# Bias products moved, absolute sums shared anew, and every input laid out in DRAM in the order of its transfers

## The chip, the cores and the metric

The kernel runs on all eight cores of one Trainium2 chip as one program. The time is that of the slowest core, in device microseconds (us). Four sequences of 512 rows are split so that each core owns 256 rows; no core talks to another. Every execution starts with all inputs in DRAM and ends when the last rows of the result have landed there.

## What is computed

The reference is a two-layer graph attention over a context, added to `x`, and then a feed-forward block with quantised weights and activations:

```python
x = x + _L0_xattn_ref(ctx_512, _layernorm(x, axis=-1), W0, a_self0, a_neigh0, b0, W1, a_self1, a_neigh1, b1)
x = x + _L0_ffn_ref(_layernorm(x, axis=-1), L0_ffn_W1, L0_ffn_W2)
...
def gat_layer(x, adj, W, a_self, a_neigh, b):
    feat = jnp.einsum('nf,hfo->hno', x, W)
    e = attn_self[:, :, None] + attn_neigh[:, None, :]
    e = jax.nn.leaky_relu(e, LRELU_ALPHA)
    e = e + MASK_VAL * (1.0 - adj)[None, :, :]        # MASK_VAL = -1e10
    alpha = jax.nn.softmax(e, axis=-1)
    return jax.nn.elu(out + b)
...
def _weight_quant(w):                                  # ternary weights
    scale = 1.0 / jnp.clip(jnp.mean(jnp.abs(w)), 1e-05)
    wq = jnp.clip(jnp.round(w * scale), -1.0, 1.0) / scale
...
h = jax.nn.silu(_bitlinear(x, W1))                     # 512 -> 2048
return _bitlinear(h, W2)                               # 2048 -> 512
```

## The kernel before

The "adjacency" is a normalised row of `x` times a mask value of ten thousand million, so a row attends to its largest element alone unless two elements nearly tie. The kernel finds the largest element of each row, turns that into a 0/1 selection, multiplies selections (two hops, two layers) and applies the two weight matrices `w0` and `w1` to the selected context. A verdict at the end proves that this was allowed; otherwise a general branch, never taken here, computes it in full.

Each engine runs one hand-written list of calls, in that order: `sync_program`, `gpsimd_program`, `tensor_program`, `scalar_program`, `vector_program`. Semaphores tie the lists together. The stages, by the names that the rest uses:

- **Loads** (SyncE, in one queue): four row blocks of `x`, the packed context, `w0`, then the first feed-forward weight (`ff1`, 4 MB, seven pieces of 512 KB and two of 256 KB), `w1` (two pieces of 512 KB) after the fourth piece of `ff1`, and `ff2` like `ff1`. The bias row `b1` (2 KB) goes by ScalarE's queue.
- **Selection**: `largest` on VectorE, `mark_not_top` on ScalarE, `turn_rows` on TensorE, `first_hop` on VectorE, `join_hops`, `both_hops`, `select_ctx`, `gat_first`, then `exp_first` (ScalarE) and `elu_first` (VectorE), four chunks each.
- **Second layer**: for each of the two tiles of 128 owned rows, `bias_second(t)` puts ones times the bias into a PSUM bank and `gat_second(t)` accumulates four products onto it. Then `exp_second`, `elu_second`, `add_attention`, `centre` and `round_x`.
- **Weight scale**: the mean of the absolute weights needs a sum over all pieces of `ff1` (`sum_pieces(0, n)`), then over `ff2` (`sum_pieces(1, n)`). The table `SUMS` says which of the two engines, VectorE or ScalarE, sums which piece. `weight_total(i)` on TensorE adds the partitions once every piece is summed, `weight_scale(i)` gives the scale.
- **Rounding and products**: `round_pieces` and `clip_block` make ternary `ff1` weights, `hidden(t)` multiplies, `silus` and `hidden_max` follow; `round_h`, `turn_h` and `copy_hT` make the second operand; the pieces of `ff2` are rounded and clipped in the order `PROJECT`, and `project` multiplies them as they come ready. `result` writes the sum, in one store for tile 0 and two half stores for tile 1.
- **keep_clock(n)** is n products on a bank whose content nobody reads; they do nothing but keep TensorE busy.

```python
for j in range(4):
    load(0, j)
for n in range(2):
    sp.dma_start(w1[:, 2 * n:2 * n + 2], A["w1"][:, 2 * n:2 * n + 2]).then_inc(w1_in[n], 16)
for j in range(4, len(LOADS)):
    load(0, j)
```

## Time and profile before

| what | us |
|---|---|
| median of the runs shown | 71.92 (71.2 to 73.94) |
| the profiled execution, whole | 70.84 |
| its slowest core's span | 68.9 (core 1) |
| spans of the eight cores | 65.9 to 68.9 |
| busy on core 1 | TensorE 51.6, VectorE 46.8, ScalarE 42.3, GpSimd 16.7 |
| time outside the span | 1.94 (70.84 - 68.9) |

Every core runs the same list on other data, and its loads share the memory with the other cores', so the eight cores meet the same instruction at different times. The times of a core are counted from its own first instruction.

### The profile page before, as it was taken

The numbers are of one execution on the slowest core, as the hardware profiler recorded it, in microseconds if no ns is written. First come the engines' busy times: TensorE is split into PE (matmuls) and PEld (weight loads), VectorE is DVE, ScalarE is ACT, GpSimd is POOL, SyncE is SP. The second block draws the span as 40 slices with busy tenths as digits, with TensorE's granted clock in tenths as the row PEclk, the third lists the DMA queues.
The fourth block names the chain that finished last, engine by engine and source line by source line (L and its number), as shares of the span: only waits on it lengthen the run. The fifth ranks groups of instructions, "written<-read, shape, count | busy, mean of one in ns | idle before, by whom it ended". The sixth has DMA issues, their size and how long they took to land.

```text
span 68.9 us, 792 instructions; the slowest of 8 cores (65.9 to 68.9 us)
## 1 busy us (share of the span) xinstructions
PE 51.6 (75%) x218; PEld 23.5 (34%) x218; DVE 46.8 (68%) x98; ACT 42.3 (61%) x73; POOL 16.7 (24%) x39
## 2 busy tenths in 40 slices
PE   0799988885099999706998725999995659999700
PEld 0333456571044443203233212334651613344200
DVE  3145635979910049998999999959997298990620
ACT  0817488688700097999997599364879399950000
POOL 4200050003000000378896001591605400000000
PEclk9999999999856999998569998569999975799999
DMA  0698999999899999999998300000000000000062
GB/s 0 153 288 232 315 308 276 316 288 205 302 414 369 230 349 326 293 345 314 328 320 324 123 5 0 0 0 0 0 0 0 0 0 0 0 10 0 14 221 89
DMA packets 4185, 11.63 MB, mean 169 GB/s; under 512 B 465, under 2 KB 721, under 8 KB 4178
## 3 DMA queue, kind: packets, MB, share of 16 engines
q1 hardware_dynamic: 4032, 11.42, 53.9%
q10 hardware_dynamic: 146, 0.13, 0.6%
q8 instruction: 3, 0.05, 0.3%
q14 instruction: 4, 0.03, 0.2%
HBM read 11.02 MB, written 0.52 MB: 168 GB/s over the span
## 4 chain that ended last, share of the span: by engine, by line
PE 44%; DMA 19%; DVE 11%; ACT 10%; SPq 7%; issue 3%; DVEq 1%; ACTq 0%
DMA w<-in_w 19%; PE bank_pair L750 14%; PE bank L772 13%; PE bank L711 8%; PE bank_pair L671 4%; DVE w_sums L971 4%; ACT w2q L852 4%; SPq L560 3%; ACT hqT L896 3%; PE bank L671 3%; SPq L564 2%; ACT hidden L890 2%; PE bank_pair L760 1%; PE bank L731 1%; DVE x_after_attention L987 1%
## 5 line engine op out<-in xcount | busy, mean ns | idle before, releaser
L971 DVE TENSOR_REDUCE w_sums<-ff_raw 128x1 f32<-128x1024 f32 (+1 forms) x10 | 10.8, 1101 | 0.4 <-DMA ff_raw<-in_ff 0.4
L711 PE MATMUL bank<-w,hT 128*128 128x512 f32 x16 | 8.6, 698 | 2.6 <-DMA w<-in_w 2.6
L750 PE MATMUL bank_pair<-w1q,xqT 128*128 128x512 bf16 x32 | 9.5, 458 | 1.2 <-ACT xqT L882 1.0
L671 PE MATMUL bank_pair<-clock_fill 128*128 128x512 bf16 x22 | 8.0, 519 | 2.1 <-DVE clock_fill L1092 2.1
L772 PE MATMUL bank<-w2q,hqT 128*128 128x512 bf16 x32 | 8.8, 438 | 0.8 <-DVE w2q L1033 0.8
L890 ACT ACTIVATE hidden<-bank_pair,x_dequant 128x1024 f32<-128x1024 f32 x4 | 4.5, 1114 | 4.0 <-PE bank_pair L750 3.6
L711 PEld LDWEIGHTS bank<-w,hT 128*128 128x128 f32 x16 | 3.6, 231 | 7.3 <-issue 4.2
L750 PEld LDWEIGHTS bank_pair<-w1q,xqT 128*128 128x128 bf16 x32 | 3.4, 114 | 7.4 <-issue 4.6
L671 PE MATMUL bank<-clock_fill 128*128 128x512 bf16 x24 | 5.8, 379 | 0.0
L772 PEld LDWEIGHTS bank<-w2q,hqT 128*128 128x128 bf16 x32 | 3.4, 108 | 5.8 <-issue 2.3
L1038 DVE TENSOR_REDUCE h_block_max<-hidden 128x1 f32<-128x1024 f32 x4 | 4.8, 1209 | 0.8 <-ACT hidden L890 0.8
L983 DVE SCALAR_TENSOR_TENSOR gat_out<-elu_exp_second,bank 128x512 f32<-128x512 f32 x2 | 1.4, 682 | 5.7 <-ACT elu_exp_second L872 5.7
L872 ACT ACTIVATE elu_exp_second<-bank,neg_one 128x512 f32<-128x512 f32 x2 | 1.4, 688 | 6.2 <-PE bank L711 6.2
L859 ACT ACTIVATE w2q<-ff_raw,w_scale 128x1024 int16<-128x1024 f32 x4 | 4.5, 1143 | 1.1 <-DVE w_scale L1011 1.1
L822 ACT ACTIVATE not_largest<-x_rows,top 128x512 f16<-128x512 f32 x4 | 2.9, 722 | 3.2 <-DVE top L956 3.1
L956 DVE MAX8 top<-x_rows 128x8 f32<-128x512 f32 x4 | 2.8, 692 | 3.1 <-DMA x_rows<-in_x 2.9
L852 ACT ACTIVATE w2q<-ff_raw 128x1024 bf16<-128x1024 f32 (+1 forms) x5 | 4.8, 967 | 0.0
L896 ACT ACTIVATE hqT<-bank_pair 128x1024 bf16<-128x1024 f16 x4 | 4.0, 1015 | 0.8 <-PE bank_pair L760 0.8
L671 PEld LDWEIGHTS bank_pair<-clock_fill 128*128 128x128 bf16 x22 | 2.5, 126 | 5.4 <-issue 3.0
L859 ACT ACTIVATE w1q<-ff_raw,w_scale 128x1024 int16<-128x1024 f32 x4 | 4.3, 1139 | 0.0
L589 POOL TENSOR_SCALAR far<-top 128x1 f32<-128x1 f32 x4 | 1.1, 292 | 11.2 <-DVE x_rounded L1003 11.2
L818 ACT ACT_TABLE_LOAD x2 | 2.6, 1283 | 2.0 <-DVE b_over_ones L1087 2.0
(107 smaller groups left out, 87.6 us busy)
## 6 DMA issues: line engine op xcount, KB each, us to landing
ff_raw<-in_ff SPq DMA_DIRECT2D x14, 512.0 KB, 18.0
x_rows<-in_x SPq DMA_DIRECT2D x4, 256.0 KB, 4.3
w<-in_w SPq DMA_DIRECT2D x2, 512.0 KB, 13.3
ff_raw<-in_ff SPq DMA_DIRECT2D x4, 256.0 KB, 18.0
ctx_b_a<-in_ctx SPq DMA_DIRECT2D x1, 266.0 KB, 5.7
w<-in_w SPq DMA_DIRECT2D x1, 256.0 KB, 6.0
out<-result SPq DMA_DIRECT2D x1, 256.0 KB, 2.5
out<-result SPq DMA_DIRECT2D x1, 128.0 KB, 2.5
```

Of the source, the lines that this page charges most:

```text
L671: nc.tensor.matmul(unused[:, 0:D], fill[:, 0:P], fill[:], start=True, stop=True)
L711: last = nc.tensor.matmul(ps_g[t][:], hT[:, c, t * P:(t + 1) * P], w1[:, c, :], start=False, stop=(c == KD - 1))
L750: last = nc.tensor.matmul(ps_1[f], xqT[:, t, kc, :], w1q[:, f, kc, :], start=(kc == 0), stop=(kc == KD - 1))
L772: last = nc.tensor.matmul(ps_out[t][:], hqT[:, t, kc, :], w2q[:, kc, :], start=(n == 0), stop=(kc == sum(PROJECT[-1]) - 1))
L822: nc.scalar.activation(S[:, t, :], X[:, t, :], ACT.Sign, scale=-1.0, bias=top[:, t, 0:1]).then_inc(not_top, 1)
L852: nc.scalar.activation(halves(wq, i, first, count), halves(raw, i, first, count), ACT.Abs, accum_out=wsums[:, i, n:n + 1]).then_inc(summed ...
L859: nc.scalar.activation(piece(wint, i, j), piece(raw, i, j), ACT.Copy, scale=wscale[:, i:i + 1]).then_inc(rounded[i]["act"], 2)
L890: nc.scalar.activation(hid[:, t, first * D:(first + count) * D], pair[first // 2][:, at:at + count * D], ACT.Silu, scale=xdq[:, t:t + 1]). ...
L896: nc.scalar.activation(hqT[:, t, h:h + HK].rearrange("p c n -> p (c n)"), ps_h[t][:, h * P:(h + HK) * P], ACT.Copy, bias=-ROUND16).then_in ...
L956: nc.vector.max(top[:, t, :], X[:, t, :]).then_inc(top_done, 1)
L971: nc.vector.tensor_reduce(wsums[:, i, n:n + 1], halves(raw, i, first, count), AX.X, ALU.add, apply_absolute_value=True).then_inc(summed[i] ...
L1038: link.add(nc.vector.tensor_reduce(hmx[:, t, n:n + 1], hid[:, t, first * D:(first + count) * D], AX.X, ALU.max, apply_absolute_value=True))
```

## The change

It does seven things.

1. `bias_second(0)` goes from ahead of `turn_rows(0)` to behind `turn_rows(1)`, and `bias_second(1)` to between the two calls of `gat_second`. The row of ones and the bias row change places in their tile, so the load of the bias no longer waits for a fill.
2. `first_hop(0)` goes ahead of `largest(1)` on VectorE.
3. The two pieces of `w1` are loaded behind the second piece of `ff1`, not the fourth.
4. `SUMS` changes: of `ff1`, ScalarE's pieces were 3, 4 and 7 and are now 4, 5 and 7; of `ff2`, piece 5 goes from VectorE to ScalarE. On VectorE, pieces 2 and 3 of `ff1` are summed behind `elu_first`; on ScalarE the sums of 4 and 5 stand behind `exp_second(0)`, and the squares of `w1` ahead of it.
5. Late on ScalarE, the sums of `ff2` all stand ahead of `copy_hT(0)`; on VectorE `closest` goes behind the last sum and `largest_spread` into the projecting loop; on GpSimd `round_h(1)` goes ahead of `spread_factors` and `spread_root`.
6. `keep_clock(3)` twice round `turn_x(1)`, and `keep_clock(4)` ahead of `turn_h(1)`; the third store of the result goes from ScalarE's queue to SyncE's.
7. The host lays `x`, `w1`, `ff1` and `ff2` out so that what one transfer reads is one stretch of DRAM. Before, a transfer of `ff1` read 4 KB from each of 128 rows of 32 KB, one of `x` 2 KB from each of 128 rows of 8 KB. The runs of one partition stay as long as they were.

```diff
+FF_LOADS = [(2 * j, 2) for j in range(7)] + [(14, 1), (15, 1)]
...
-    SUMS = [[("dve", 0, 2), ("dve", 2, 2), ("dve", 4, 2), ("act", 6, 2), ("act", 8, 2), ("dve", 10, 2), ("dve", 12, 2),
+    SUMS = [[("dve", 0, 2), ("dve", 2, 2), ("dve", 4, 2), ("dve", 6, 2), ("act", 8, 2), ("act", 10, 2), ("dve", 12, 2),
...
 def load(i, j):
-    sp.dma_start(halves(raw, i, *LOADS[j]),
-                 halves([A["ff1"], A["ff2"]], i, *LOADS[j])).then_inc(ff_in[i][j], 16)
+    first, count = LOADS[j]
+    block = A["ff1" if i == 0 else "ff2"][first * P * PC // 2:(first + count) * P * PC // 2]
+    sp.dma_start(halves(raw, i, first, count), block.rearrange("(p d) -> p d", p=P)).then_inc(ff_in[i][j], 16)
...
-        for j in range(4):
+        for j in range(2):
             load(0, j)
         for n in range(2):
-            sp.dma_start(w1[:, 2 * n:2 * n + 2], A["w1"][:, 2 * n:2 * n + 2]).then_inc(w1_in[n], 16)
-        for j in range(4, len(LOADS)):
+            sp.dma_start(w1[:, 2 * n:2 * n + 2].rearrange("p c d -> p (c d)"),
+                         A["w1"][n * P:(n + 1) * P, :]).then_inc(w1_in[n], 16)
+        for j in range(2, len(LOADS)):
             load(0, j)
...
-        sp.wait_ge(outr[1], 1)
-        sp.dma_start(out_v[:, 1, 0:D // 2], res[:, 1, 0:D // 2]).then_inc(stored[1], 16)
+        for n in range(2):
+            part = slice(n * D // 2, (n + 1) * D // 2)
+            sp.wait_ge(outr[1], n + 1)
+            sp.dma_start(out_v[:, 1, part], res[:, 1, part]).then_inc(stored[1], 16)
...
-            "x": chunked(rolled(rolled(i["x"][g], 0), 1)).reshape(P, RT * N),
+            "x": rolled(rolled(i["x"][g], 0), 1),
```

TensorE's list from the start to the second layer's products, before. `clock_fill` marks a `keep_clock`, `b_over_ones` the bias products, `not_largest` the turned rows, `first_hop` `join_hops`, and `bank<-w,hT` `gat_second`.

```order
L671 MATMUL bank_pair<-clock_fill 128x512 x9
L705 MATMUL bank<-b_over_ones,ones 128x512 x2
L676 MATMUL bank<-ident,not_largest 128x128 x4
L671 MATMUL bank_pair<-clock_fill 128x512 x3
L676 MATMUL bank<-ident,not_largest 128x128 x4
L671 MATMUL bank_pair<-clock_fill 128x512 x2
L685 MATMUL bank_pair<-first_hop,not_largest 128x256 x16
L694 MATMUL bank<-both_hops,ctx_b_a 128x256 x4
L701 MATMUL bank_pair<-yT,w 128x256 x4
L671 MATMUL bank<-clock_fill 128x512 x2
L711 MATMUL bank<-w,hT 128x512 x8
```


and the same stretch now:

```order
L677 MATMUL bank_pair<-clock_fill 128x512 x9
L682 MATMUL bank<-ident,not_largest 128x128 x4
L677 MATMUL bank_pair<-clock_fill 128x512 x3
L682 MATMUL bank<-ident,not_largest 128x128 x4
L711 MATMUL bank<-ones_over_b,ones 128x512
L677 MATMUL bank_pair<-clock_fill 128x512 x2
L691 MATMUL bank_pair<-first_hop,not_largest 128x256 x16
L700 MATMUL bank<-both_hops,ctx_b_a 128x256 x4
L707 MATMUL bank_pair<-yT,w 128x256 x4
L677 MATMUL bank<-clock_fill 128x512 x2
L717 MATMUL bank<-w,hT 128x512 x4
L711 MATMUL bank<-ones_over_b,ones 128x512
L717 MATMUL bank<-w,hT 128x512 x4
```


Two bias products stood third; one now stands behind the second turning, the other between the two halves of the second layer.

VectorE's list from the first row block to the second layer, before (`top` is `largest`, `w_sums` a sum of a weight piece):

```order
L956 MAX top<-x_rows 128x8 x3
L960 TENSOR_SCALAR first_hop<-bank 128x4x128
L956 MAX top<-x_rows 128x8
L960 TENSOR_SCALAR first_hop<-bank 128x4x128
L965 TENSOR_SCALAR both_hops<-bank_pair 128x256 x2
L971 TENSOR_REDUCE w_sums<-ff_raw 128x1 x3
L1064 TENSOR_REDUCE ctx_sumsq<-ctx_squares 128x4
```


and now:

```order
L963 MAX top<-x_rows 128x8
L967 TENSOR_SCALAR first_hop<-bank 128x4x128
L963 MAX top<-x_rows 128x8 x3
L967 TENSOR_SCALAR first_hop<-bank 128x4x128
L972 TENSOR_SCALAR both_hops<-bank_pair 128x256 x2
L978 TENSOR_REDUCE w_sums<-ff_raw 128x1 x2
L1071 TENSOR_REDUCE ctx_sumsq<-ctx_squares 128x4
```


The turning's result is taken up after the first row block, and two sums, not three, stand ahead of the first `elu_first`. The other two stand further on, between the last `elu_first` and `elu_second(0)`. Before:

```order
L977 TENSOR_SCALAR elu_exp_first<-elu_exp_first 128x256
L978 SCALAR_TENSOR_TENSOR hT<-bank_pair,ctx_b_a,elu_exp_first 128x256
L983 SCALAR_TENSOR_TENSOR gat_out<-elu_exp_second,bank 128x512
L987 SCALAR_TENSOR_TENSOR x_after_attention,x_sum<-gat_out,x_rows 128x512
```


and now, with the two sums ahead of `gat_out`:

```order
L984 TENSOR_SCALAR elu_exp_first<-elu_exp_first 128x256
L985 SCALAR_TENSOR_TENSOR hT<-bank_pair,ctx_b_a,elu_exp_first 128x256
L978 TENSOR_REDUCE w_sums<-ff_raw 128x1 x2
L990 SCALAR_TENSOR_TENSOR gat_out<-elu_exp_second,bank 128x512
L994 SCALAR_TENSOR_TENSOR x_after_attention,x_sum<-gat_out,x_rows 128x512
```


Whoever waits for `elu_second(0)` now also waits for pieces 2 and 3 of `ff1`.

ScalarE's list from the last `silus` into the rounding of `ff2`, before (`hqT` is `copy_hT`):

```order
L890 ACTIVATE hidden<-bank_pair,x_dequant 128x1024 x2
L852 ACTIVATE w2q,w_sums<-ff_raw 128x1024
L896 ACTIVATE hqT<-bank_pair 128x1024 x2
L852 ACTIVATE w2q,w_sums<-ff_raw 128x1024
L852 ACTIVATE w2q,w_sums<-ff_raw 128x512
L859 ACTIVATE w2q<-ff_raw,w_scale 128x1024
L896 ACTIVATE hqT<-bank_pair 128x1024
L859 ACTIVATE w2q<-ff_raw,w_scale 128x1024
```


and now:

```order
L899 ACTIVATE hidden<-bank_pair,x_dequant 128x1024 x2
L861 ACTIVATE w2q,w_sums<-ff_raw 128x1024 x3
L861 ACTIVATE w2q,w_sums<-ff_raw 128x512
L905 ACTIVATE hqT<-bank_pair 128x1024 x2
L868 ACTIVATE w2q<-ff_raw,w_scale 128x1024
L905 ACTIVATE hqT<-bank_pair 128x1024
L868 ACTIVATE w2q<-ff_raw,w_scale 128x1024
L905 ACTIVATE hqT<-bank_pair 128x1024
```


Four sums of `ff2` run in one piece, and the two copies stand behind them, right ahead of the first rounding.

## Rows read from the trace of the kernel before

**Rows 1.** Span and mean granted TensorE clock of three of the eight cores.

```profile
core 1: 68.9 us, clock 0.901
core 2: 68.1 us, clock 0.975
core 6: 67.0 us, clock 0.949
```

**Rows 2.** Chain that ended last, core 1: start us, us, what.

```profile
5.96 13.04 DMA w<-in_w
28.53 2.86 DVE w_sums L971 x3
52.38 1.65 ACT w2q L852 x4
```

**Rows 3.** Core 2, TensorE in time: start us, us, instruction, idle before.

```profile
7.28 3.77 PE L705 MATMUL bank<-b_over_ones,ones 2*128 2x512 f32 x4 [1.17 <-DMA b_over_ones<-in_b]
...
13.91 1.91 PE L685 MATMUL bank_pair<-first_hop,not_largest 128*128 128x256 f16 x16
...
21.23 7.11 PE L711 MATMUL bank<-w,hT 128*128 128x512 f32 x16 [0.26 <-DVE hT L978]
...
32.22 0.36 PE L731 MATMUL bank<-w_sums,ones 128*128 128x9 f32 x2 [2.54 <-DVE w_sums L971]
...
53.09 0.39 PE L731 MATMUL bank<-w_sums,ones 128*128 128x9 f32 x2 [1.51 <-ACT w2q L852]
...
55.18 8.58 PE L772 MATMUL bank<-w2q,hqT 128*128 128x512 bf16 x31 [0.27 <-DVE w2q L1033]
```

**Rows 4.** Core 2, VectorE in time, same columns.

```profile
16.31 3.46 DVE L971 TENSOR_REDUCE w_sums<-ff_raw 128x1 f32<-128x1024 f32 x3
...
25.66 0.69 DVE L983 SCALAR_TENSOR_TENSOR gat_out<-elu_exp_second,bank 128x512 f32<-128x512 f32 x1 [2.41 <-ACT elu_exp_second L872]
...
29.14 2.93 DVE L971 TENSOR_REDUCE w_sums<-ff_raw 128x1 f32<-128x1024 f32 x3
```

**Rows 5.** Core 2, single DMA issues: start, then KB and us to landing.

```profile
4.96 0.56 SPq L560 DMA_DIRECT2D ff_raw<-in_ff  x1
ff_raw<-in_ff SPq DMA_DIRECT2D x1, 512.0 KB, 11.0
...
6.86 0.72 SPq L570 DMA_DIRECT2D w<-in_w  x1
w<-in_w SPq DMA_DIRECT2D x1, 512.0 KB, 15.1
...
9.56 0.64 SPq L560 DMA_DIRECT2D ff_raw<-in_ff  x1
ff_raw<-in_ff SPq DMA_DIRECT2D x1, 256.0 KB, 19.8
```

**Rows 6.** Core 2, ScalarE in time, 47 to 55 us.

```profile
47.50 1.05 ACT L852 ACTIVATE w2q<-ff_raw 128x1024 bf16<-128x1024 f32 x1
...
49.46 1.94 ACT L896 ACTIVATE hqT<-bank_pair 128x1024 bf16<-128x1024 f16 x2 [0.82 <-PE bank_pair L760]
...
51.28 1.06 ACT L852 ACTIVATE w2q<-ff_raw 128x1024 bf16<-128x1024 f32 x1
...
54.17 1.15 ACT L859 ACTIVATE w2q<-ff_raw,w_scale 128x1024 int16<-128x1024 f32 x1 [1.13 <-DVE w_scale L1011]
```

**Rows 7.** Page: granted clock and GB/s in 40 slices, core 1.

```profile
PEclk9999999999856999998569998569999975799999
...
GB/s 0 153 288 232 315 308 276 316 288 205 302 414 369 230 349 326 293 345 314 328 320 324 123 5 0 0 0 0 0 0 0 0 0 0 0 10 0 14 221 89
```

**Rows 8.** TensorE, the second block of hidden products, core 1 and core 2.

```profile
42.03 5.31 PE L750 MATMUL bank_pair<-w1q,xqT 128*128 128x512 bf16 x16 [0.98 <-ACT xqT L882]
...
42.74 3.63 PE L750 MATMUL bank_pair<-w1q,xqT 128*128 128x512 bf16 x16 [0.98 <-ACT xqT L882]
```

**Rows 9.** Core 7, SyncE queue, a store of the result.

```profile
64.98 1.26 SPq L578 DMA_DIRECT2D out<-result  x1
```

More of the change, by code:

```diff
@@ L525, in one_neighbour @@
     wtotal, scaled = each("wtotal", 2), each("scaled", 2)
-    chain, pchain, b1_ones, cols_set, ident_set, norms_set, warmed = (one(n) for n in (
-        "chain", "pool_chain", "b1_ones", "cols_set", "ident_set", "norms_set", "warmed"))
+    chain, pchain, cols_set, ident_set, norms_set, warmed = (one(n) for n in (
+        "chain", "pool_chain", "cols_set", "ident_set", "norms_set", "warmed"))
     top_done, not_top, turned, first_hop_set, hop_mm = (one(n) for n in (
@@ L548, in halves @@
         return tensor[i][:, first * PC // 2:(first + count) * PC // 2]
-    LOADS = [(2 * j, 2) for j in range(NP - 1)] + [(2 * NP - 2, 1), (2 * NP - 1, 1)]
+    LOADS = FF_LOADS
     def wait_loaded(eng, i, first, count):
@@ L661, in gpsimd_program @@
         round_h(0)
+        round_h(1)
         spread_factors()
         spread_root()
-        round_h(1)
         pool.wait_ge(verdict_ready, 1)
@@ L785, in tensor_program @@
         turn_rows(1)
+        bias_second(0)
         pe.wait_ge(x_in[RT - 1], 16)
@@ L791, in tensor_program @@
         keep_clock(2, single[0])
-        for t in range(OT):
-            gat_second(t, range(KD))
+        gat_second(0, range(KD))
+        bias_second(1)
+        gat_second(1, range(KD))
         keep_clock(4, single[0])
@@ L798, in tensor_program @@
         hidden(0, range(0, FC))
+        keep_clock(3, single[1])
         turn_x(1)
+        keep_clock(3, single[1])
         hidden(1, range(0, FC))
@@ L805, in tensor_program @@
         weight_total(1)
+        keep_clock(4, single[0])
         turn_h(1)
@@ L915, in scalar_program @@
             exp_first(c)
-        sum_pieces(0, 3)
         square_w0()
-        exp_second(0)
         square_w1(0)
         square_w1(1)
+        exp_second(0)
+        sum_pieces(0, 4)
+        sum_pieces(0, 5)
+        square_x2(0)
         exp_second(1)
-        sum_pieces(0, 4)
         copy_xT(0)
-        square_x2(0)
         sum_pieces(0, 7)
@@ L937, in scalar_program @@
         sum_pieces(1, 4)
-        copy_hT(0, range(2))
+        sum_pieces(1, 5)
         sum_pieces(1, 6)
         sum_pieces(1, 7)
+        copy_hT(0, range(2))
         round_pieces(1, range(0, 1))
@@ L1093, in vector_program @@
         largest(0)
+        first_hop(0)
         largest(1)
         largest(2)
-        first_hop(0)
         largest(3)
@@ L1133, in vector_program @@
         hidden_max(1, 0, 0, 2)
-        closest()
-        sum_pieces(1, 5)
         hidden_max(1, 1, 2, 2)
@@ L1138, in vector_program @@
         round_h(1)
-        largest_spread()
         sum_pieces(1, 8)
+        closest()
         weight_scale(1)
-        for first, count in PROJECT:
+        for n, (first, count) in enumerate(PROJECT):
+            if n == 5:
+                largest_spread()
             if ROUND[1][first // 2] == "dve":
@@ L1204, in chunked, with blocks @@
         return w.reshape(-1, P, w.shape[1]).transpose(1, 0, 2)
+    def blocks(w, layout):
+        return np.concatenate([w[:, first * D:(first + count) * D].reshape(-1) for first, count in layout])
     maps = []
@@ L1224 @@
             "b0": i["L0_xattn_b0"].reshape(D), "b1": layer1["b"].reshape(D),
[L1225 to L1226 removed]
+            "ff1": blocks(chunked(rolled(i["L0_ffn_W1"], 1).T).reshape(P, KD, FC, D).transpose(0, 2, 1, 3).reshape(P, KD * FF),
+                          FF_LOADS),
+            "ff2": blocks(chunked(rolled(i["L0_ffn_W2"], 0).T).reshape(P, KF * D), FF_LOADS),
         }
```

30 lines of the change are left out of this document (12 added, 18 removed).

## The prediction

> **What bounds the kernel now.** I read the spans of the cores first. They lie within 3 us, and the slowest, core 1, is not slow for the same reason as the next, core 2 [rows 1]. So one chain of waits is not enough: a gain on core 1 alone leaves 68.1 us. The chain on core 1 says that 13 us of it are a wait for the first piece of `w1`, that the scale of `ff1` waits for VectorE's sums, and that the scale of `ff2` waits for ScalarE's [rows 2]. Core 2, read in time on TensorE, starts its second layer 2.2 us later than core 1 and waits for VectorE (`hT`), not for a load: its bias products waited for their own load until 7.28 us and then ran 3.77 us, ahead of everything, so that `join_hops` began at 13.91 [rows 3]. On VectorE three sums of 3.46 us stood between the selection and `elu_first` [rows 4]. Cores 5 and 7 show core 2's picture. I therefore work the sum out on core 2 and check the others against it. In its last third every core is alike: from the total of `ff1` (32.22 on core 2) to the end of the last product (55.18 + 8.58 = 63.76) are 31.54 us, and 4.3 us of results and stores follow.
>
> **The selection.** One bias product still stands ahead of `join_hops`, one is gone from there. The two took 3.77 us at the half clock [rows 3], so what stays is 1.9 at that clock and 0.95 at the full one; the wait for the bias load is gone as well, since by then it has long landed. Against that, the row of core 2 shows that rows turned 3.7 us sooner will wait for `x` and `mark_not_top` instead. Gain: from 1.9 (all of the first product's time) to 2.8; I take 2.6, since the turning becomes bound by the row maxima. `first_hop(0)` ahead of `largest(1)` makes VectorE wait one round trip, hidden behind the load of the second row block on most cores. On core 1, where that block comes early, I expect `join_hops` up to 0.4 us later.
>
> **The second layer.** Core 2's `gat_second` started at 21.23. It gains the 2.6 and a third of the 3.46 us of sums, 1.15 [rows 4]: 17.5. Is `w1` there? Its first piece now takes the place of the third piece of `ff1`, which landed at 4.96 + 11.0 = 15.96 [rows 5]; yes, if the loads run as before. On core 1 the same change lifts the 13 us wait. Half of the 7.11 us of products [rows 3] ends at 21.05, `exp_second` takes 0.7: 21.75. The bias product between the tiles delays only the second tile, which nobody waits for yet; uncovered it would cost 0.95. Here comes **the new wait**: VectorE has the sum of piece 3 ahead of `elu_second(0)`. It now lands where the second piece of `w1` did, at 6.86 + 15.1 = 21.96 [rows 5], and its sum takes 1.15: `elu_second(0)` starts at 23.1, not 21.75. Before it was 25.66 [rows 4], so 2.55 us are gained of 3.9.
>
> **The scale of ff1.** From `elu_second(0)` to the end of `round_x` are 3.48 us (25.66 to 29.14 [rows 4]), so VectorE is at 26.6. Its old three sums of 2.93 become two of 1.8. But the last piece of `ff1` lands at 9.56 + 19.8 = 29.36 [rows 5]; VectorE is done at 30.0. ScalarE now sums piece 5 (512 KB) and has the square, the second exponential, the copy and its last sum behind it; by the same durations this ends at 30.6. So the total comes at 30.6 instead of 32.22: **1.6 us**, and it is now bound by the load. On core 1 the load is 2.7 us ahead and the total comes near 27.6 instead of 31.5.
>
> **From there to the total of ff2.** ScalarE had two copies (1.94 us) and an idle 0.82 between its sums [rows 6]. The sums now run in one piece from the end of the last `silus` (47.50 for the first): the total leaves out 0.82 + 1.94 and takes in one sum more of 1.05 and 0.1 of gaps: 1.6. VectorE loses that sum and `closest`, so it is ready sooner. I take **1.55**.
>
> **From the total of ff2 to the last product.** The copies now stand between the total and the first rounding: ScalarE's rounding, at 54.17 before [rows 6], comes only about 0.8 sooner, not 1.6, and the last clipped piece too. TensorE though was behind its operands: it ran its 32 products in 8.6 us with the clock at half for over a third of them. TensorE had idled for 1.51 us before the second total [rows 3], and on core 1 the page shows the clock down in the slices from 55 us on [rows 7]. `round_h(1)` on GpSimd stands ahead of the small verdict steps, so `turn_h(1)` isn't held, and `keep_clock(4)` fills the gap before it. If the dip goes, the products end with the operands, 10.3 us behind the total against 10.67 (53.09 to 63.76 [rows 3]); with the dip they end 10.9 behind it. So from both totals together: 1.3 to 2.0; I take **1.8**.
>
> **The middle and the tail.** `keep_clock(3)` twice is 0.65 us each at the full clock, 1.3 at the half. On core 2 it fits round `turn_x(1)`, behind which TensorE waits 0.98 [rows 8]; at the half clock 0.3 of it would show. It may save what core 1 lost: 5.31 us for the sixteen products that took 3.63 on core 2 [rows 8]. The third store waits behind the second on SyncE: its issue can take 1.26 us [rows 9], 0.45 after which ScalarE used to issue it. Cost 0 to 0.8; I take 0.1.
>
> **The layout.** No row shows a load from one stretch. The bounds from the nearest rows: the rate lies near 320 GB/s from slice 5 to slice 21, at best 414, and at worst 205 [rows 7]. Behind `x` core 2 loads 5.8 MB (context, `w0`, `ff1`, `w1`) from about 9 to 29.4 us, 285 GB/s: at 414 the last piece would land 6 us sooner, at 205 it would land 8 later. Both are single slices that never lasted, so the range takes in only part of the second. I take no change: the runs are still 4 KB, with the DMA engines busy nearly all the time. A rule of the Trainium skill speaks for more ("DMA: Bandwidth & Descriptors", on latency and other measured facts): row pitches at large powers of two slow copies down, and tiles laid out contiguously have the full rate. It gives 207 GB/s at 512 KiB against 214 at the padded pitch, 3%; by it, as an estimate, the last piece would land 0.6 us sooner and the sum below would be 0.6 less. No run yet shows a pitch's price.
>
> **The sum**, on core 2: 30.6 (total of ff1) + 31.54 - 1.8 + 4.3 + 0.1 = 64.75 us. Cores 5 and 6, whose load is as late, give 63.9 and 64.4 the same way; core 1 gives 61.3, or 63 with its slow block. The slowest core is 64.75; with the 1.94 us outside the span 66.7, against 70.84 profiled: 4.1 us less. The runs' median lay 1.1 above the profiled execution, and one profile can't say why; I add half of that: **67.2**.
>
> **Rivals.**
> - *The load gets faster.* Stalled packets vanish with the layout. For it: rates of 369 to 414 in two slices [rows 7]. Then the total of `ff1` is bound by the engines, at 28.4 on the latest core (its turning and second layer, with the bias product now between the tiles), and the span is 28.4 + 29.7 + 4.4 = 62.5: about 64.9 with the rest. By the page of the Trainium skill named above, too, tiles in one stretch run at the full rate.
> - *The clock eats it.* The fill doesn't hold the clock; a late core has both the slow hidden block (1.7, rows 8) and the dip at the end (0.5), and a long store (0.7): 67.2 + 2.9 = 70.1. For it: four dips on core 1 [rows 7]. Against it: six of eight cores ran that block fast.
> - *It doesn't do what it says.* The bias product still waits for its load, which landed as late as 8.1 us on core 5; the turning ends after that, so it costs nothing. If the bias load lands at 11, `join_hops` stays at 13, 1.7 later than I have it; of that the new wait for piece 3 hides 1.35, and the time is 67.6.
> - *Slower.* The loads of `ff1`, now what the total waits for, run slower from one stretch, because sixteen engines read neighbouring rows and meet in the same part of the memory. The span is 68.9 again when the total comes at 34.7, so when the last piece lands at 33.5 instead of 29.4: 15% longer for what took 27 us. From 21% on it is slower by over 2%; at 25%, 6.7 us, the time is 73.9.
>
> **Chances.** Forecast with the load as before 0.50; faster load 0.28; clock 0.12; bias late 0.03; slower load 0.07 (half of it past the same time). The range takes in the faster load and all but the worst of the clock: 64.6 to 69.9. Two per cent is 1.4 us, about what a measurement can tell from no change: faster below 70.5 is 0.89, within it 0.07, slower 0.04.
>
> **What would show it.** In the profile after: `join_hops` on the cores that waited for the bias near 11 us; `gat_second` near 17 on all cores; VectorE waiting for `ff_raw` ahead of `gat_out` on the late cores; the total of `ff1` released by a load or by ScalarE's last sum at 27.5 to 30.6; no copy between ScalarE's sums of `ff2`; 19.3 us between the two totals; the last products in 7 to 8 us. I am wrong if `w1` lands after 18, if VectorE's new wait is over 2 us, or if the products at the end still take 8.8.

## The result, and the profile after

The changed kernel takes 66.13 us in the median of ten runs (65.34 to 66.55), the kernel before beside it 72.55 (71.07 to 74.31): ratio 0.922, 95% interval 0.907 to 0.937. The ratio compares only fast executions, those in which no die lags the other at a lower clock, and as these are few (two of the changed kernel's) the verdict by it is open; but every run of the changed kernel, at most 66.55, lies below every run of the kernel before, at least 71.07. The forecast was 67.2, its range 64.6 to 69.9. The profiled execution took 65.53 us, 1.73 of it outside the longest span.

Spans and granted clocks, kernel after, the cores of [rows 1]:

```profile
core 1: 62.0 us, clock 1.000
core 2: 62.0 us, clock 1.000
...
core 6: 63.8 us, clock 0.956
```

Core 6 is the slowest now; the whole set lies between 61.4 and 63.8. TensorE on core 2 in time (start us, us, instruction, idle before), to be laid beside [rows 3]:

```profile
8.72 1.12 PE L711 MATMUL bank<-ones_over_b,ones 2*128 2x512 f32 x2
...
10.21 1.91 PE L691 MATMUL bank_pair<-first_hop,not_largest 128*128 128x256 f16 x16
...
17.13 3.67 PE L717 MATMUL bank<-w,hT 128*128 128x512 f32 x8
20.73 1.12 PE L711 MATMUL bank<-ones_over_b,ones 2*128 2x512 f32 x2
21.78 3.70 PE L717 MATMUL bank<-w,hT 128*128 128x512 f32 x8
...
27.87 0.39 PE L737 MATMUL bank<-w_sums,ones 128*128 128x9 f32 x2 [1.30 <-ACT w1q L861]
...
47.39 0.35 PE L737 MATMUL bank<-w_sums,ones 128*128 128x9 f32 x2
...
50.67 7.13 PE L778 MATMUL bank<-w2q,hqT 128*128 128x512 bf16 x29 [0.30 <-DVE w2q L1040]
```

`join_hops` starts 3.7 us sooner than in [rows 3], `gat_second` 4.1, the total of `ff1` 4.35 (32.22 to 27.87), the total of `ff2` 5.7, and the last product ends 5.96 sooner (57.80 after 63.76). The two totals lie 19.52 us apart where there were 20.87, and the products end 10.41 behind the second where there were 10.67. So 4.35 of the 5.96 us come ahead of the first total.

VectorE on core 2, beside [rows 4]:

```profile
19.06 2.33 DVE L978 TENSOR_REDUCE w_sums<-ff_raw 128x1 f32<-128x1024 f32 x2
21.56 0.69 DVE L990 SCALAR_TENSOR_TENSOR gat_out<-elu_exp_second,bank 128x512 f32<-128x512 f32 x1 [0.17 <-ACT elu_exp_second L881]
...
25.05 1.85 DVE L978 TENSOR_REDUCE w_sums<-ff_raw 128x1 f32<-128x1024 f32 x2
```

`gat_out` waited 2.41 us in [rows 4] and waits 0.17 here, for ScalarE and not for a piece of `ff1`. Single DMA issues of core 2, beside [rows 5] (an issue, then KB and us to landing): the first piece of `w1`, the fourth piece of `ff1`, and its last.

```profile
4.59 0.57 SPq L573 DMA_DIRECT2D w<-in_w  x1
w<-in_w SPq DMA_DIRECT2D x1, 512.0 KB, 11.1
...
6.46 0.65 SPq L564 DMA_DIRECT2D ff_raw<-in_ff  x1
ff_raw<-in_ff SPq DMA_DIRECT2D x1, 512.0 KB, 13.5
...
9.92 0.52 SPq L564 DMA_DIRECT2D ff_raw<-in_ff  x1
ff_raw<-in_ff SPq DMA_DIRECT2D x1, 256.0 KB, 16.3
```

The first piece of `w1` is there at 15.7, the fourth piece of `ff1` at 20.0 where I had expected 21.96, the last at 26.2 where it was 29.4. The row blocks of `x` come sooner too: the second lands between 4.2 and 4.9 us on the eight cores, where it was 5.1 to 8.3 (issue plus time to landing, as for the rows above). ScalarE on core 2 around both totals, beside [rows 6]:

```profile
27.10 0.62 ACT L861 ACTIVATE w1q<-ff_raw 128x512 bf16<-128x512 f32 x1
27.62 0.19 ACT L861 ACTIVATION_READ_ACCUMULATOR w1q<-ff_raw 128x1 f32 x1
...
35.02 2.12 ACT L899 ACTIVATE hidden<-bank_pair,x_dequant 128x1024 f32<-128x1024 f32 x2 [1.53 <-POOL x_dequant L644]
...
45.55 1.04 ACT L861 ACTIVATE w2q<-ff_raw 128x1024 bf16<-128x1024 f32 x1
46.50 0.19 ACT L861 ACTIVATION_READ_ACCUMULATOR w2q<-ff_raw 128x1 f32 x1
46.59 0.62 ACT L861 ACTIVATE w2q<-ff_raw 128x512 bf16<-128x512 f32 x1
47.11 0.19 ACT L861 ACTIVATION_READ_ACCUMULATOR w2q<-ff_raw 128x1 f32 x1
47.21 1.92 ACT L905 ACTIVATE hqT<-bank_pair 128x1024 bf16<-128x1024 f16 x2
49.02 1.14 ACT L868 ACTIVATE w2q<-ff_raw,w_scale 128x1024 int16<-128x1024 f32 x1
```

The total of `ff1` comes right behind ScalarE's last sum (27.81), which stands behind its copy of the turned rows, which waits for TensorE. The last piece had landed at 26.2. The third row is a wait that was not there before: the first `silus` stands 1.53 us for `x_dequant` on GpSimd. The last six rows show the new order: sum, sum, and the copies behind them. The product for the total needs that last sum and not the copies: it runs at 47.39, while ScalarE copies.

Up to the last product core 6 differs from core 2 by one thing, which puts it 1.3 us behind (59.1 against 57.8 us); the other 0.5 of the 1.8 us between their spans come after it, in the results and stores. One window of it (length; busy us and count of PE, PEld, DVE, ACT, POOL; granted clock, DMA share, GB/s), the row of TensorE in that window, and VectorE before it:

```profile
10.20:13.60 3.40, 3.40 (x18) 2.18 (x16) 0.35 (x1) 1.07 (x4) 0.38 (x1) 0.53 0.97 339
```

```profile
10.21 3.42 PE L691 MATMUL bank_pair<-first_hop,not_largest 128*128 128x256 f16 x16
```

```profile
6.55 0.42 DVE L967 TENSOR_SCALAR first_hop<-bank 128x512 f16<-128x512 f16 x1 [1.89 <-PE bank L682]
```

`join_hops` starts at 10.21 on both cores and takes 1.91 on one, 3.42 on the other, where the granted clock is 0.53: that is the lower level, 1.2 GHz, most of the time. Before it VectorE had waited 1.89 us for the first turned rows, and so TensorE 0.93 for the second. Cores 3 and 7 lost the clock in `join_hops` too (2.83 and 3.16 us), after TensorE had waited 1.23. The wait alone doesn't decide it: cores 0 and 5 waited 1.23 as well, a little earlier, and ran `join_hops` in 1.91. What else it takes is the subject of experiments 5, 9, 10 and 12.

### The profile page after: what moved, and what is told of

Read it like the earlier page. It is cut to its first block, busy times and chain, and to the rows that moved or that the text cites. A ratio compares the mean times of both kernels' runs of the same rounds, so it can differ in the third digit from the quotient of the medians.

```text
span 63.8 us, 814 instructions; the slowest of 8 cores (61.4 to 63.8 us)
## 1 busy us (share of the span) xinstructions
PE 50.6 (79%) x228; PEld 23.6 (37%) x228; DVE 45.7 (72%) x97; ACT 43.2 (68%) x75; POOL 18.9 (30%) x39
## 4 chain that ended last, share of the span: by engine, by line
PE 38%; ACT 21%; POOL 14%; DVE 13%; issue 7%; DVEq 1%; ACTq 0%; POOLq 0%
PE bank_pair L677 7%; ACT w2q L861 7%; PE bank_pair L756 6%; PE bank L717 6%; PE bank_pair L691 5%; ACT hidden L899 5%; PE bank L778 4%; ACT hqT L905 3%; PE bank L700 3%; PE bank_pair L707 3%; POOL x_dequant L644 3%; ACT w2q L868 3%; POOL far L605 2%; DVE w2q L1023 2%; POOL x_rstd L638 2%
## 5 line engine op out<-in xcount | busy, mean ns | idle before, releaser
L978 DVE TENSOR_REDUCE w_sums<-ff_raw 128x1 f32<-128x1024 f32 (+1 forms) x9 | 9.6, 1091 | 0.0
L756 PE MATMUL bank_pair<-w1q,xqT 128*128 128x512 bf16 x32 | 7.6, 379 | 2.3 <-issue 1.7
L677 PE MATMUL bank<-clock_fill 128*128 128x512 bf16 x34 | 8.5, 379 | 0.0
L778 PE MATMUL bank<-w2q,hqT 128*128 128x512 bf16 x32 | 7.8, 380 | 0.6 <-DVE w2q L1040 0.3
L717 PE MATMUL bank<-w,hT 128*128 128x512 f32 x16 | 7.4, 603 | 0.0
L861 ACT ACTIVATE w2q<-ff_raw 128x1024 bf16<-128x1024 f32 (+1 forms) x6 | 5.8, 976 | 0.0
L650 POOL TENSOR_SCALAR h_rounded<-hidden,h_absmax 128x2048 f16<-128x2048 f32 (+1 forms) x2 | 3.6, 1822 | 2.9 <-DVE h_absmax L1052 2.9
L677 PEld LDWEIGHTS bank<-clock_fill 128*128 128x128 bf16 x34 | 3.2, 100 | 3.4 <-issue 0.6
L1040 DVE TENSOR_SCALAR w2q<-w2q 128x1024 bf16<-128x1024 int16 (+1 forms) x9 | 3.4, 396 | 0.9 <-ACT w2q L868 0.7
L972 DVE TENSOR_SCALAR both_hops<-bank_pair 128x256 f32<-128x256 f32 x2 | 0.8, 424 | 3.9 <-PE bank_pair L691 3.9
```

What stands on the lines that cost most here:

```text
L650: nc.gpsimd.tensor_scalar(h16[:, t, 0:width], hid[:, t, 0:width], ham[:, t, 2:3], ROUND16, ALU.mult, ALU.add).then_inc(hq, 1)
L677: nc.tensor.matmul(unused[:, 0:D], fill[:, 0:P], fill[:], start=True, stop=True)
L717: last = nc.tensor.matmul(ps_g[t][:], hT[:, c, t * P:(t + 1) * P], w1[:, c, :], start=False, stop=(c == KD - 1))
L756: last = nc.tensor.matmul(ps_1[f], xqT[:, t, kc, :], w1q[:, f, kc, :], start=(kc == 0), stop=(kc == KD - 1))
L778: last = nc.tensor.matmul(ps_out[t][:], hqT[:, t, kc, :], w2q[:, kc, :], start=(n == 0), stop=(kc == sum(PROJECT[-1]) - 1))
L861: nc.scalar.activation(halves(wq, i, first, count), halves(raw, i, first, count), ACT.Abs, accum_out=wsums[:, i, n:n + 1]).then_inc(summed ...
```

## The experiments

Medians of six to eight runs each. The kernel before, beside them, took 72.68 (1 to 4), 72.84 (5 to 8) and 72.42 (9 to 12), against 72.55 beside the changed kernel; gains and losses below are medians against 66.13. Ratios to the kernel before exist for 5 to 9 and 12 alone. Traces are of one execution each, so what is read from one core of a trace is firmer where all eight show it.

**1. The layout alone**, on the kernel before.

```diff
-    sp.dma_start(halves(raw, i, *LOADS[j]), halves([A["ff1"], A["ff2"]], i, *LOADS[j]))
+    block = A["ff1" if i == 0 else "ff2"][first * P * PC // 2:(first + count) * P * PC // 2]
+    sp.dma_start(halves(raw, i, first, count), block.rearrange("(p d) -> p d", p=P))
```

> The kernel before with nothing changed but the layout of x, w1, ff1 and ff2 in DRAM. If the layout does little, as the prediction took it, the time is within 1 us of before (71.5 to 73.5) and on the latest core the last piece of ff1 still lands near 29 us. If the layout quickens the load, that piece lands near 27, the wait for w1 on the cores that have it gets shorter, and the time is 1 to 2 us below before.

Measured: 70.82 us (70.54 to 71.53), 1.9 less than before in the medians. The lowest times are the same, 70.54 and 70.64; what is gone are the high ones, up to 74.07 before. Core 3, its last two pieces of `ff1`, issued between 9 and 12 us:

```profile
ff_raw<-in_ff SPq DMA_DIRECT2D x2, 256.0 KB, 15.4
```

Before, the last piece took 19.8 us on core 2 [rows 5]. The second row block of `x` lands between 4.3 and 5.3 us. But four cores still run 3.78 us of bias products, with `join_hops` at 12.7, and they are the four slowest. That the orders keep the layout from being worth more is likely from this, not shown.

**2. The changed kernel with the old layout**: the same edit the other way.

> The changed kernel with all its orders, but the DRAM layout of before. If the orders carry the gain and the layout nothing, 66 to 66.5, the same as the changed kernel. By the prediction's own sum for an unchanged load, 66.7 to 67.2, with the total of ff1 at 30 to 30.6 on the late cores, held by the load. If the layout carries most of the gain, 69 or more.

Measured: 68.57 us (68.16 to 69.04). The orders alone bring 4.1 us, the layout on top of them 2.4. TensorE on core 2, the slowest:

```profile
6.27 0.61 PE L679 MATMUL bank<-ident,not_largest 128*128 128x128 f16 x4 [0.18 <-ACT not_largest L828]
8.28 1.46 PE L674 MATMUL bank_pair<-clock_fill 128*128 128x512 bf16 x3 [1.40 <-DMA x_rows<-in_x]
9.76 0.61 PE L679 MATMUL bank<-ident,not_largest 128*128 128x128 f16 x4
10.30 2.07 PE L708 MATMUL bank<-ones_over_b,ones 2*128 2x512 f32 x2
...
13.13 3.62 PE L688 MATMUL bank_pair<-first_hop,not_largest 128*128 128x256 f16 x16
```

Every duration here is that of half speed: 0.61 for 0.40, 2.07 for 1.12, 3.62 for 1.91. TensorE waited 1.40 us for a row block of `x` and then met the bias product. Cores 0 and 7 look much the same; the totals of `ff1` of the three come at 31.5 to 32.8, those of the other five at 27.9 to 29.8. The late cores are not held by the last piece of `ff1`, which lands at 27.9 to 29.0 there: their totals follow the end of the second tile by 2.38 us, as in the changed kernel. They are the ones whose second row block of `x` landed latest, at 7.5 to 8.2 us, where it lands by 4.9 in the changed kernel. So the layout's 2.4 us come to the slowest cores mainly through `x` and the speed of TensorE in the selection, not through `ff1`. A run with `x` alone laid out anew, which would show it, is missing. From the total on, all eight are as in the changed kernel (19.5 us, 10.42 us). This is the case that the forecast was made for, and it is 1.4 us above it.

**3. Both bias products ahead of the first turning**, as before.

```diff
         keep_clock(9, quarter[3])
+        bias_second(0)
+        bias_second(1)
         turn_rows(0)
...
         turn_rows(1)
-        bias_second(0)
```

> The changed kernel with both bias products again ahead of the first turning of rows. The bias load is issued early (it landed by 2.9 us), so if only the wait for it cost time, nothing changes: 66.1. If the products themselves stand in the way of the turning, they cost up to 0.95 us at the full clock (one more product ahead of the selection) and take 1.05 from between the two tiles, and the time is 66.1 to 67.0.

Measured: 68.16 us (67.61 to 69.26), 2.0 more, and more than both expectations. `join_hops` starts at 11.1 to 11.7 on seven cores and 13.5 on core 6, and `gat_second` at 19.3 to 21.0. Part of that is speed and not order: `join_hops` takes 3.62 us on five cores and 2.52 to 2.73 on the other three, and nowhere 1.91. Behind the second tile, which is free of its bias product, the total of `ff1` comes sooner, but the first `silus` then waits longer for `x_dequant` on GpSimd, 2.50 us on core 0 where it was 1.53, so that the two totals lie 20.37 apart. On cores 4 and 7 they lie 21.9 apart: there the second hidden block took 5.1 us, with the fills in place.

**4. Without the fill** round `turn_x(1)` and ahead of `turn_h(1)`.

```diff
-        keep_clock(3, single[1])
         turn_x(1)
-        keep_clock(3, single[1])
...
-        keep_clock(4, single[0])
         turn_h(1)
```

> The changed kernel without the ten new filling products (3 and 3 round turn_x(1), 4 ahead of turn_h(1)). If they hold the clock, the last 32 products take 8.6 to 9.0 us again instead of 7.8 to 8.4 and the time is 0.5 to 0.8 higher, 66.6 to 66.9, and on some cores the second hidden block takes 5.3 us (up to 1.7 more). If moving the sums alone keeps the idle stretch short, nothing changes: 66.1.

Measured: 67.93 us (67.03 to 68.24), 1.8 more, where 0.5 to 0.8 had been expected. The second hidden block takes 5.31 us, or 5.06, on six of eight cores. On core 7, and in the changed kernel on core 6:

```profile
40.38 5.31 PE L756 MATMUL bank_pair<-w1q,xqT 128*128 128x512 bf16 x16 [1.22 <-ACT xqT L888]
```

```profile
38.66 0.81 PE L677 MATMUL bank<-clock_fill 128*128 128x512 bf16 x3
40.03 3.63 PE L756 MATMUL bank_pair<-w1q,xqT 128*128 128x512 bf16 x16 [0.56 <-ACT xqT L891]
```

The products of `ff2` end 10.41 us behind their total with or without the fill. So the fill holds the clock in the middle here, though experiments 3, 5 and 9 lose it there in spite of the fill. At the end the moved sums are enough without it.

**5. The second bias product between the two turnings** in place of between the tiles.

```diff
         turn_rows(0)
+        bias_second(1)
...
-        bias_second(1)
         gat_second(1, range(KD))
```

> The changed kernel with the second bias product moved from between the two tiles of the second layer to right behind the first turning of rows, where TensorE idles 1.2 us for the second row block. The prediction held that between the tiles it delays only what nobody waits for: then nothing changes, 66.1. The rival, read from the trace after: the total of ff1 follows the end of the second tile by 2.4 us on six of eight cores (fill, turning, copy, last sum), so the product's 1.05 us are on the path, the total comes 1.05 sooner there, the two cores held by the load gain less, and the time is 65.1 to 65.5.

Measured: 68.66 us (68.60 to 69.41), ratio 0.964 (0.955 to 0.974): 2.5 more, and both expectations missed. From `gat_second` to the total of `ff1` it takes 9.87 us where the changed kernel has 10.74, so the product between the tiles had been on the path to that total. It had not been on the path of the whole: the next wait takes the 0.87 back. On core 7:

```profile
39.96 2.12 ACT L899 ACTIVATE hidden<-bank_pair,x_dequant 128x1024 f32<-128x1024 f32 x2 [2.50 <-POOL x_dequant L644]
```

That wait was 1.53, and from the start of `gat_second` to the total of `ff2` it takes 30.24 us here and 30.26 in the changed kernel. So moving the product can gain nothing, and the 2.5 us must come from ahead of `gat_second` or from the clock. Both are there. On cores 0, 2, 3 and 5 the second hidden block took 5.2 to 5.3 us in spite of the fills. And core 7, with cores 1 and 4, never reached full speed ahead of `join_hops`:

```profile
6.45 2.07 PE L711 MATMUL bank<-ones_over_b,ones 2*128 2x512 f32 x2
...
10.27 2.07 PE L711 MATMUL bank<-ones_over_b,ones 2*128 2x512 f32 x2
...
13.10 3.62 PE L691 MATMUL bank_pair<-first_hop,not_largest 128*128 128x256 f16 x16
```

TensorE had no idle time there at all. The other five cores reached full speed early and fell back in `join_hops` (2.86 to 3.43 us), also without a pause ahead of it. That left the product itself as the suspect: its operands have two rows.

**6. `w1` behind the fourth piece of `ff1` again.**

```diff
-        for j in range(2):
+        for j in range(4):
             load(0, j)
```

> The changed kernel with w1 again behind the fourth piece of ff1. If the early load of w1 matters, its first piece lands near 18 instead of 15 us while the operands are ready at 17 to 18.5, and the time is 0.5 to 1.2 higher, 66.6 to 67.3. If the second layer is held by its operands on the slowest cores anyway, nothing changes: 66.1 to 66.3.

Measured: 67.71 us, but 66.09 to 70.52; ratio 0.931 (0.916 to 0.945). `gat_second` starts at 17.8 to 19.9 us instead of 16.5 to 18.7. In three of the seven executions, the ones of 69.6 us and more, two or four neighbouring cores had a mean clock of 0.85 to 0.89, which no execution of the changed kernel shows (experiment 10 comes back to it). The median of the other four is 66.98. So the early load of `w1` is worth about 0.9 us, within what was expected; the 1.6 of the medians is not its price.

**7. The late orders as before**: the shares of `ff2`, the copies between the sums, `closest` ahead of VectorE's sum, `round_h(1)` behind the verdict steps. The fills stay.

```diff
         sum_pieces(1, 4)
-        sum_pieces(1, 5)
+        copy_hT(0, range(2))
         sum_pieces(1, 6)
         sum_pieces(1, 7)
-        copy_hT(0, range(2))
```

> The changed kernel with the late orders of before: piece 5 of ff2 summed by VectorE, two of ScalarE's sums behind copy_hT(0), closest and largest_spread in their old places, round_h(1) behind the verdict's steps on GpSimd; the fills stay. By the prediction's term the totals are 20.9 us apart again instead of 19.5 and the time is 1.3 to 1.6 higher, 67.4 to 67.7. If TensorE's clock carried the late gain, only 0.3 or less: 66.1 to 66.4.

Measured: 67.20 us (66.67 to 67.64), ratio 0.941 (0.929 to 0.953): 1.1 more, a little under what was expected. TensorE on core 2:

```profile
50.45 0.39 PE L737 MATMUL bank<-w_sums,ones 128*128 128x9 f32 x2 [1.51 <-ACT w2q L861]
...
52.54 7.70 PE L778 MATMUL bank<-w2q,hqT 128*128 128x512 bf16 x32
```

The totals lie 21.2 us apart, 1.68 more; the products end 9.79 behind the second, 0.63 less. The difference is the 1.1. The products run at full speed here as well, 32 in 7.70 us, with the sums back in their old places: the fill alone is enough against the dip, as the moved sums were in experiment 4. The wait of 1.51 for ScalarE's last sum is back, the same as in [rows 3].

**8. GpSimd's `x_rstd(0)` and `x_dequant(0)` ahead of `row_distances`.**

```diff
-        row_distances()
         x_rstd(0)
         x_dequant(0)
+        row_distances()
```

> The changed kernel with x_rstd(0) and x_dequant(0) ahead of row_distances on GpSimd. In the trace after, ScalarE waits 1.53 us for x_dequant before the first silus. If that wait is on the path, 0.4 us can be had (the second pair of silus is then bound by the products, and the block behind it by the copy of the second tile), and the time is 65.7. If the stall is taken back by the pair of silus that then run together, 66.1.

Measured: 65.84 us (65.28 to 66.77), ratio 0.919 (0.909 to 0.929). The totals lie 19.32 apart, 0.2 less on every core. The wait of 1.53 is gone, and 0.2 is what it was worth: ScalarE waits 1.11 for TensorE's hidden products one step later instead.

**9. Experiment 5 with the bias operand filled up to 128 rows** by zeros, so that the same two products contract over all partitions.

```diff
-    b1 = sb("ones_over_b1", [2, D], FP32)
+    b1 = sb("ones_over_b1", [P, D], FP32)
...
-            nc.tensor.matmul(ps_g[t][:], ones[0:2, :], b1[:], start=True, stop=False)
+            nc.tensor.matmul(ps_g[t][:], ones[:], b1[:], start=True, stop=False)
```

> The kernel of the run with the second bias product behind the first turning, which came out 2.5 us slower than the changed kernel, with one edit: the bias operand has 128 rows (ones, bias, 126 rows of zeros) instead of 2. Theory: TensorE stays at, or falls back to, half speed round products of two rows; on three of eight cores both took 2.07 us instead of 1.12, and all products to the end of join_hops took double. With full rows these stretches go at full speed, join_hops takes 1.9 us on all cores and the time falls to 65.3 to 66.5. Rival: the place in the list, not the height of the operand, costs the time, and it stays at 68.5.

Measured: 66.00 us (65.89 to 66.37), ratio 0.929 (0.924 to 0.935), 2.7 less than experiment 5. Core 1, one of the three that had stayed at half speed:

```profile
6.97 1.64 PE L711 MATMUL bank<-ones_over_b,ones 128*128 128x512 f32 x2
...
9.32 1.08 PE L711 MATMUL bank<-ones_over_b,ones 128*128 128x512 f32 x2
...
10.66 1.91 PE L691 MATMUL bank_pair<-first_hop,not_largest 128*128 128x256 f16 x16
```

With all rows the speed rises within the first product, and `join_hops`, 2.86 to 3.62 us on every core of experiment 5, takes 1.91 on all eight here. Two things differ between the lists: the filled rows, and a start 0.66 us later, since VectorE fills the operand first. The later start is an unlikely cause: core 6 of experiment 5 turned its first rows at 6.47 us, nearly as late as core 1 here (6.54), and fell to 3.43 us in `join_hops`, while cores 3, 5 and 6 here turned theirs at 6.03 to 6.25 and didn't. But the filled rows don't hold the clock later: on cores 0, 1 and 7, the three slowest of this run, the second hidden block took 5.1 to 5.2 us.

**10. The first bias product behind `gat_first`**, with two more products of fill in its old place.

```diff
-        bias_second(0)
-        keep_clock(2, quarter[3])
+        keep_clock(4, quarter[3])
...
         gat_first()
-        keep_clock(2, single[0])
+        bias_second(0)
```

> The changed kernel with the first bias product moved from behind the second turning to behind gat_first, in the place of two fills, and four fills ahead of join_hops instead of two. If two-row products ahead of join_hops slow it (in the trace after it took 2.8 to 3.3 us on three late cores and 1.9 on the others), join_hops takes 1.9 everywhere and the slowest core gains 0.5 to 0.9: 65.2 to 65.6. If not, the product's 1.05 only stands at another place on the path, 0.5 later: 66.1 to 66.6.

Measured: 67.50 us (66.22 to 68.34), 1.4 more. Its expectation had two halves. The front does what it should: `join_hops` at 9.1 to 9.7 and in 1.91 us on every core, the total of `ff1` at 27.5 to 28.1 where the slowest core had 29.4. Cores 2, 4 and 7 waited 0.85 to 1.01 us ahead of the second turning, as long as core 6 of the changed kernel, and kept the speed, now that no product of two rows follows. Then the gain is lost. The granted clock in 40 slices of the span of the slowest core, and its second hidden block:

```profile
PEclk9999999999999999888888888888888888888875
```

```profile
39.09 4.38 PE L756 MATMUL bank_pair<-w1q,xqT 128*128 128x512 bf16 x16 [0.53 <-ACT xqT L890]
```

From slice 17, 26 us, to the end the granted clock reads 0.8 (0.81 in the window from 39 to 44 us): neither of the two levels, and the block takes 4.38 us where it took 3.63. All eight cores show it, and on all the totals lie 21.45 us apart and the products end 11.15 behind the second. The Trainium skill ("TensorE: Matmul & The Clock Gate", Part 1, on the clock gate) describes such a third state: a current limit takes a whole die to 13/16 of the clock once a third core of it runs dense products. The number agrees here (0.81).

The runs that were not profiled tell how often. A profiled core at 0.81 has a mean clock of 0.88 to 0.89 over its span. Cores between 0.86 and 0.89 stand in five of the six executions, and the sixth took 66.22 us, the time of the changed kernel. So without the limit this order gains or costs nothing that can be told from one execution.

**11. Experiments 10 and 8 together.**

> The same with x_rstd(0) and x_dequant(0) ahead of row_distances on GpSimd, which by itself was worth 0.3 us. If the two add up, 0.2 to 0.4 below the run without it.

Measured: 67.22 us (67.02 to 67.39). Only cores 2 and 3 are at 0.81 this time, with 21.5 us between the totals; the other six have 19.33. So two cores of a die can be held down while the other two are not. The rule just cited has the whole die slowed; the measurement decides here. Cores with a mean clock of 0.86 to 0.89 stand in all eight executions, and over experiments 6, 8 and 10 to 12 they always come as one or more of the pairs 0 and 1, 2 and 3, 4 and 5, 6 and 7. That is 13 of 14 executions of experiments 10 and 11, two of six of experiment 12 and none of seven of experiment 9, all on one chip, and none of the changed kernel. So this version brings the limit on nearly every time, if these cores are at 0.81 as the profiled ones are: a mean alone doesn't say at what speed a core stood. Why so small an edit does it stays open.

**12. `first_hop(0)` behind the third `largest`**, as before the change.

```diff
         largest(0)
-        first_hop(0)
         largest(1)
         largest(2)
+        first_hop(0)
```

> The changed kernel with first_hop(0) again behind the third largest. By the prediction it costs or saves at most 0.4 us: 65.7 to 66.5. If VectorE's early round trip is what delays the turning of the second block, the time falls to 65.6; if it frees TensorE's bank sooner, it rises to 66.6.

Measured: 65.53 us (64.12 to 67.25), ratio 0.912 (0.891 to 0.933). VectorE and TensorE on core 6:

```profile
4.18 1.93 DVE L963 MAX8 top<-x_rows 128x8 f32<-128x512 f32 x3 [2.17 <-DMA x_rows<-in_x]
6.55 0.42 DVE L967 TENSOR_SCALAR first_hop<-bank 128x512 f16<-128x512 f16 x1 [0.44 <-PE bank L682]
```

```profile
9.39 1.91 PE L691 MATMUL bank_pair<-first_hop,not_largest 128*128 128x256 f16 x16
```

The step runs at 6.55 us as in the changed kernel, but three row maxima have run in the time that VectorE had waited. `join_hops` starts at 8.8 to 9.9 on the eight cores (9.6 to 10.5) and `gat_second` at 16.2 to 16.8 on all of them (16.5 to 18.7). No core drops to half speed in `join_hops`. It is the fastest kernel of the study in the median, 0.6 us below the changed one, though the intervals overlap. Two of its six executions, 66.82 and 67.25, have a pair or two at a mean clock of 0.86 to 0.89; the median of the other four is 64.76, 1.4 below the changed kernel.

## Why the prediction was right, and which of its steps were not

The direction, the size and the place (most of it ahead of the total of `ff1`) came out, and 66.13 lies inside the range. Yet the time is inside partly by luck, as two errors cancel: with the load as it was, which the forecast assumed, the kernel takes 68.57 (experiment 2), 1.4 above the forecast, and the layout, taken as nothing, brings 2.4 of it back.

- **"I take no change"** for the layout failed: it is worth 2.4 us on top of the orders (experiment 2), and 1.9 alone in the medians, with the lowest times equal and only the highest gone (experiment 1). The bounds were wide enough, and the rival that named it had 0.28 and 64.9 us; the truth lies between it and the forecast. But both priced the last piece of `ff1`, 3.2 us sooner on core 2, and on the late cores of experiment 2 that piece held nothing. The row blocks of `x`, which neither priced, are what those cores had waited for.
- **The selection.** A gain of 2.6 on the late core was too much without the layout: experiment 2 has `join_hops` at 12.6 to 13.1 on its three late cores, 0.8 to 1.3 sooner than the 13.91 of [rows 3], and at half speed, 3.62 for 1.91. The step priced the product that stays and left out what it does to `join_hops` behind it.
- **The 13 us on core 1** were misread. The row of [rows 2] is the time from the issue of the first piece of `w1` to its landing. TensorE waited 2.61 us for it, and then ran the sixteen products in 8.59 us where core 2 took 7.11:

```profile
19.04 8.59 PE L711 MATMUL bank<-w,hT 128*128 128x512 f32 x16 [2.61 <-DMA w<-in_w]
```


- **`first_hop(0)`** "hidden behind the load": VectorE waited 1.89 us for it (core 6), and the move costs 0.6 us in the medians, 1.4 in executions without the low clock (experiment 12), on nearly every core and not on core 1 alone. On core 1 `join_hops` came 0.84 later (9.37 to 10.21), not "up to 0.4".
- **The second layer.** `gat_second` at 17.5 was forecast: 16.5 to 18.7 came. `w1` was in time, as the step said.
- **The new wait for a piece of `ff1`** did not come: the piece landed at 20.0 and `gat_out` waited for ScalarE. The layout has a share in that, which no run takes apart.
- **The bias product between the tiles** "delays only the second tile, which nobody waits for yet". Wrong for the total of `ff1`: the path there is second tile, turned rows, ScalarE's copy, its last sum, and experiment 5 has it 0.87 us shorter. For the whole time it came out right for a reason that the forecast didn't have: GpSimd's `x_dequant` is later still, and takes the 0.87 back.
- **"Now bound by the load"**, the total of `ff1`: wrong for six of eight cores, where it comes 2.39 us behind the end of the second tile. On cores 4 and 5 it comes 3.1 to 3.2 us behind, and there a late piece of `ff1` had held a sum up. With the old layout, the case of the forecast, it was as wrong: seven of eight cores have the 2.38 us.
- **Between the totals**, 1.55 forecast and 19.3 us: on core 2 1.35 and 19.52. On top of the fills, experiment 7 gives 1.68 for the orders.
- **The end** was forecast at 10.3 us behind the total: 10.41. The reason given was half wrong. The dip needed no `keep_clock(4)`: it went by the moved sums alone (experiment 4), and by the fills alone (experiment 7). What the fills did was keep the second hidden block at 3.63, which the forecast had only as "it may save". They are worth 1.8 us over the eight cores.
- **The tail** was forecast at 4.4 us from the last product to the end, with 0.1 of it for the third store on SyncE. It is 4.2 on core 2 and 4.7 on core 6, the slowest. No run takes the store by itself.
- **Not foreseen at all** was GpSimd: its `x_dequant` became the last to arrive once ScalarE and TensorE were quicker. It costs 0.2 (experiment 8), and it caps what a sooner total of `ff1` can bring (experiments 3 and 5).
- **The rivals.** The clock did not eat the gain in the places named, as the fills held it and the dip at the end went; it took up to 1.5 us from cores 3, 6 and 7 in `join_hops`, where no rival had looked. The bias was not late. The load did not get slower. "Faster load" was right that the load quickened and that the engines bind the total of `ff1`, and named the wrong load.

The sum of the parts measured one by one, 2.4 for the layout, 2.0 for the bias products, 0.9 for `w1`, 1.8 for the fill and 1.1 for the late orders less 1.4 for `first_hop`, is 6.8; the whole is 6.4. That they come so close is partly luck. The slowest core is another one each time, and several of the runs lose speed in `join_hops` or in the second hidden block beside what was edited, so the parts need not add.

## What to carry to other kernels

An early product whose operands have two rows can be dear not for its own time but for the speed at which everything behind it runs: filling it up to all rows is worth a try. Before an order is changed so that an engine serves another sooner, count how long it will stand for the round trip, and put the work that needs nobody there first. And when eight cores run one list and differ by 3 us, look at the loads: a forecast for one of them needs the slowest of the others too.

## What the runs showed of the hardware

- **Two rows against 128.** With two bias products of 2 x 512 ahead of `join_hops`, TensorE was busy without a break from 4 to 16.7 us on core 7 of experiment 5 and ran all of it at half speed (1.2 GHz), 2.07 us for each; the same products of 128 x 512, 126 rows of them zeros, took 1.08 us once the speed had risen, and `join_hops` ran in 1.91 us on all eight cores (experiment 9). The whole kernel was 2.7 us faster. With the product of two rows moved behind `gat_first` instead, `join_hops` took 1.91 on all eight as well (experiments 10 and 11). It isn't the product alone: in experiment 12 the product of two rows stands ahead of `join_hops` too, TensorE doesn't wait between the two turnings, and the speed holds.
- **The granted clock doesn't show the slow start.** On that core it reads 1.00 in every window up to 16.7 us, while products took double; it read 0.53 only where a core that had been fast fell back (core 6 of the changed kernel). The durations of equal products tell the speed, the clock row only its falls.
- **Loads from one stretch landed sooner.** The last piece of `ff1` landed between 25.4 and 26.1 us over the eight cores in experiment 1, and between 26.6 and 29.5 in the kernel before; with the new orders between 25.6 and 27.9, against 25.7 and 29.0 with the old layout. The second row block of `x` landed between 4.2 and 4.9 us, against 6.0 and 8.2 with the same orders and the old layout. Runs of one partition were 4 KB in both for `ff1`, 2 KB for `x`. This agrees in direction with the rule of the Trainium skill that the prediction cited ("DMA: Bandwidth & Descriptors", latency and other measured facts), at a smaller pitch than the rule's; the effect is larger than the 3% taken from it.
- **A third value of the clock**, 0.81, held from 26 us to the end (experiment 10), or on two cores of a die alone, while the other two had 1.00 (experiment 11). By the mean clocks such cores came in neighbouring pairs (experiments 6, 8 and 10 to 12).
